# Building transposed image patches: pixel transposes on TensorE against a copied column layout placed by SBUF to SBUF transfers

**Profiler page.** The page is one execution under the profiler, slowest core; times in us unless marked ns, Lnnn a source line. Parts: engine busy times, 40 slices in busy tenths (PEclk is TensorE's granted clock), DMA queues, the critical chain, the costliest instruction groups (busy, mean ns, idle before and its releaser), DMA issues.

```text
span 1730.1 us, 42090 instructions
## 1 busy us (share of the span) xinstructions
PE 1644.1 (95%) x12912; PEld 1600.7 (93%) x12912; DVE 1397.9 (81%) x3478; ACT 1036.3 (60%) x2957; POOL 731.8 (42%) x1238
## 2 busy tenths in 40 slices
PE   5689999999999999999999999999999999999997
PEld 4589999999999999999999999999999999999986
DVE  3568889888888888888988888888888888888885
ACT  3356666666566665666665666666666666566653
POOL 0225345434444444444543534543444444444452
PEclk9789999999999999999999999999999999999999
DMA  5101111101111101111110111110111110111000
GB/s 157 31 4 46 43 38 44 43 10 44 43 38 44 44 21 32 44 39 42 44 34 18 44 43 38 44 43 11 44 43 38 44 44 21 31 44 41 12 16 21
DMA packets 31628, 66.05 MB, mean 38 GB/s; under 512 B 2892, under 2 KB 28658, under 8 KB 28914
## 3 DMA queue, kind: packets, MB, share of 16 engines
q1 hardware_dynamic: 31602, 65.72, 14.4%
HBM read 47.81 MB, written 17.89 MB: 38 GB/s over the span
## 4 chain that ended last, share of the span: by engine, by line
PE 73%; DVE 18%; issue 6%; ACT 2%; DMA 1%; POOL 0%; DVEq 0%; POOLq 0%; SPq 0%; ACTq 0%
PE feed_forward L620 14%; PE feed_forward L621 13%; PE attention L501 11%; PE attention L502 11%; PE attention L503 11%; DVE h_mid L1186 8%; PE transposing L555 4%; DVE z_norm L1206 3%; PE transposing L672 3%; PE transposing L595 3%; PE transposing L524 3%; PE transposing L547 2%; ACT tanh L951 2%; DVE hid L1229 1%; DVE patches_T_lo L1141 1%
## 5 line engine op out<-in xcount | busy, mean ns | idle before, releaser
L419 POOL TENSOR_TENSOR hid_T_lo<-hid,hid_T_hi 128x273 fp32r<-128x273 f32 x384 | 277.1, 734 | 272.2 <-ACT hid_T_hi L889 272.1
L1229 DVE TENSOR_TENSOR hid<-gated,feed_forward 128x273 f32<-128x273 f32 x384 | 166.2, 433 | 96.3 <-PE feed_forward L621 80.1
L620 PE MATMUL feed_forward<-z_T_hi,w_up_T_hi 128*128 128x274 f32 x768 | 228.6, 315 | 1.3 <-DVE gated L1220 1.3
L620 PE MATMUL feed_forward<-z_T_hi,w_gate_T_hi 128*128 128x274 f32 x768 | 220.4, 305 | 0.0
L389 POOL TENSOR_TENSOR minus_mean<-mean_var,minus_one 98x3 f32<-98x3 f32 x64 | 12.3, 192 | 475.9 <-DVE mean_var L1199 475.9
L621 PE MATMUL feed_forward<-z_T_lo,w_up_T_hi 128*128 128x274 f32 x768 | 210.4, 291 | 0.0
L621 PE MATMUL feed_forward<-z_T_lo,w_gate_T_hi 128*128 128x274 f32 x768 | 210.0, 290 | 0.0
L620 PE MATMUL feed_forward<-hid_T_hi,w_down_T_hi 128*128 128x274 f32 x768 | 203.6, 297 | 2.7 <-POOL hid_T_lo L419 2.7
L889 ACT ACTIVATE hid_T_hi<-hid 128x273 fp32r<-128x273 f32 x384 | 164.5, 428 | 65.3 <-DVE hid L1229 62.3
L621 PE MATMUL feed_forward<-hid_T_lo,w_down_T_hi 128*128 128x274 f32 x768 | 199.5, 290 | 0.0
L951 ACT ACTIVATE tanh<-feed_forward 128x273 f32<-128x273 f32 x384 | 151.8, 395 | 73.3 <-PE feed_forward L621 68.5
(11 more groups left out here) (123 smaller groups left out, 5260.7 us busy)
## 6 DMA issues: line engine op xcount, KB each, us to landing
raw_pixels<-in_x SPq DMA_DIRECT2D x32, 1176.0 KB
out_h<-result SPq DMA_DIRECT2D x64, 196.0 KB
h<-in_txt SPq DMA_DIRECT2D x64, 77.0 KB
out_h<-result SPq DMA_DIRECT2D x64, 77.0 KB
w_stage<-in_L_tok_W_embed SPq DMA_DIRECT2D x1, 768.0 KB, 10.1
result<-in_L_ffn_w_gate SPq DMA_DIRECT2D x1, 768.0 KB, 9.2
result<-in_L_ffn_w_up SPq DMA_DIRECT2D x1, 768.0 KB, 4.8
result<-in_L_ffn_w_down SPq DMA_DIRECT2D x1, 768.0 KB, 4.7
```

The costliest lines, as they stand in the source:

```text
L419: nc.gpsimd.tensor_tensor(hidT[1][:, c, 0:tokens], hid[HID(m_par, c)][:, :], hidT[0][:, c, 0:tokens].bitcast(F32), ALU.subtract).then_inc( ...
L620: nc.tensor.matmul(dst, weights[0], right[0], start=start, stop=False)
L1229: nc.vector.tensor_tensor(hid[HID(m_par, c)][:, :], ga[c % 2][:, :], fb[(2 * c + 1) % 3][:, 0:tokens], ALU.mult).then_inc(hid_done, 1)
```

**Old kernel.**

| | before |
|---|---|
| time, median of 3 runs | 1731.14 us (1730.51 to 1732.81) |
| profiled execution, span | 1730.1 us |
| PE busy | 1644.1 us, 95% |
| VectorE (DVE) busy | 1397.9 us, 81% |
| ScalarE (ACT) busy | 1036.3 us, 60% |
| GpSimd (POOL) busy | 731.8 us, 42% |
| share of the chain that ended last | PE 73%, DVE 18%, issue 6%, ACT 2%, DMA 1% |
| of it, "transposing L524" (the pixel transposes) | 3% |
| granted TensorE clock (fortieths of the span) | 0.7 and 0.8 of full speed in the second and third, 0.9 or more in all others |
| HBM traffic | 47.81 MB read, 17.89 MB written |

**Reference program.**

```python
patches = raw_pixels.reshape(B, C, 14, 16, 14, 16)
patches = patches.transpose(0, 2, 4, 1, 3, 5).reshape(B, 196, 768)
h = einsum('bnd,de->bne', patches, W_embed) + b_embed + pos_embed
h = concatenate([h, txt], axis=1)                     # 64 x 273 x 256
n = layernorm(h)
q, k, v = n @ Wq.T, n @ Wk.T, n @ Wv.T
y = softmax(q @ k.T) @ v + n
h = h + y / norm(y)
z = layernorm(h)
h = h + (silu(z @ wg.T) * (z @ wu.T)) @ wd.T          # w = w_int / 127
```

**Change tried.** The pixels are now loaded as 96 rows (image, channel, row within the patch; six transfers a pair, in pieces of 224 pixels). GpSimd copies them, in four chunks a pair, to `pixel_columns`, where each row holds for each of the 16 pixel columns its 196 patches side by side; the chunks stand in the odd slot. Five transfers per image place these columns on the 128 partitions of `patches_T_lo` (used as plain float32), a layout of six taps of 128 rows; `w_embed` is loaded in the same order. ScalarE then makes the high part and VectorE the low part in place, one instruction per image, in the even slot. The pixel transposes on TensorE, their splits out of PSUM and the reordering on ScalarE are gone. The transfers to place the columns are issued at the head of the even slot, ahead of the text load. The squares of `y` are now written to `z_norm`, and the second staging area of the weights lies over `y` and `z_norm`.

```diff
+    ROWS_IMG = channels * patch
+    TAPS = 6
+    CHUNKS = 4
+    PER_CHUNK = patch // CHUNKS
+    MOVES = ((0, 0, ROWS_IMG, 0, 0, TAPS), (ROWS_IMG, 0, ROWS_IMG, 0, TAPS, 2 * TAPS),
+             (2 * ROWS_IMG, 0, 2 * patch, 0, 2 * TAPS, patch),
+             (2 * ROWS_IMG, 2 * patch, 3 * patch, 4, patch - 4, patch - 2),
+             (2 * ROWS_IMG + patch, 2 * patch, 3 * patch, 4, patch - 2, patch))
...
+        def raw_columns(q):
+            return raw[:, :, :].rearrange("p g (q j) -> p j g q", j=patch)[:, PER_CHUNK * q:PER_CHUNK * (q + 1)]
+
+        def columns(q):
+            return col[:, PER_CHUNK * q:PER_CHUNK * (q + 1), :].rearrange("p a (g q) -> p a g q", q=grid)
...
+            def load_pixels(pair):
+                if above_zero(CHUNKS * pair):
+                    sp.wait_ge(col_set, CHUNKS * pair)
+                for bc in range(PAIR * channels):
+                    sp.dma_start(raw[bc * patch:(bc + 1) * patch, :, :],
+                                 x_img[bass.ds(pair * (PAIR * channels) + bc, 1)]).then_inc(px_loaded, 16)
+
+            def load_patches(pair):
+                sp.wait_ge(col_set, CHUNKS * (pair + 1))
+                for b in range(PAIR):
+                    for to, row, end, tap, j, j_end in MOVES:
+                        sp.dma_start(patT[1][to:to + end - row, b, tap:tap + j_end - j, :].bitcast(F32),
+                                     col[b * ROWS_IMG + row:b * ROWS_IMG + end, j:j_end, :]).then_inc(pat_loaded, 16)
...
             def slot(n, k, kind):
                 at = Slot(kind, k)
                 if kind in (SECOND, ODD):
-                    sp.wait_ge(px_moved, MOVES * (k + 1))
-                    sp.dma_start(raw[:, :], x_rows[bass.ds((k + 1) * px_rows, px_rows), :]
-                                 ).then_inc(px_loaded, 16)
+                    load_pixels(k + 1)
+                if kind == EVEN:
+                    load_patches(k + 1)
...
+            def set_columns(pair, q):                       # GpSimd
+                if q == 0:
+                    pool.wait_ge(pat_loaded, PAT_LOADED * pair)
+                    pool.sem_inc(pool_passed, 1)
+                if q == CHUNKS - 1:
+                    pool.wait_ge(embedded, DC * pair)
+                pool.wait_ge(px_loaded, PX_LOADED * (pair + 1))
+                pool.sem_inc(pool_passed, 1)
+                nc.gpsimd.tensor_copy(columns(q), raw_columns(q)).then_inc(col_set, 1)
...
                 if at.ff:                                   # GpSimd, odd slot
                     hid_lo(m, 0, 1)
+                if at.refill:
+                    set_columns(k + 1, 0)
+                if at.ff:
                     hid_lo(m, 0, 2)
+                if at.refill:
+                    set_columns(k + 1, 1)
                 inverse_norm(n)
...
                 inverse_std(1, n)
                 if at.ahead:
                     for t in range(T):
                         x_lo(n + 1, 0, t)
+                if at.refill:
+                    set_columns(k + 1, 2)
+                    set_columns(k + 1, 3)
...
-            def fill(j, pair, use, bank):                   # TensorE, six calls a pair
-                pe.wait_ge(px_moved, MOVES * pair + FILL_NEEDS[j])
-                lo, hi = FILL[j % 3]
-                if above_zero(use - 1):
-                    pe.wait_ge(tp_split, use - 1)
-                for g in range(lo, hi):
-                    src = pix[:, g, (j // 3) * HALF:(j // 3 + 1) * HALF]
-                    done = nc.tensor.transpose(tp[bank][:, (g - lo) * px_rows:(g - lo + 1) * px_rows], src,
-                                               ident[0:px_rows, 0:px_rows])
-                done.then_inc(transposed, 1)
...
-            def move_pixels(pair, step):                    # ScalarE, four calls a pair; fill_hi is gone too
...
+            def patches_hi(pair, b):                        # ScalarE
+                hi_part(patT[0][:, b], patT[1][:, b].bitcast(F32), pat_loaded, PAT_LOADED * (pair + 1), pat_hi)
...
                     tanh(m, 2)                              # ScalarE, even slot
                 if at.refill:
-                    move_pixels(k + 1, 3)
-                    fill_hi(3, at.use("fill3"), at.bank("fill3"))
+                    patches_hi(k + 1, 0)
                 weighed_hi(n, 0)
                 if at.ff:
                     hidden_hi(m, 1, 1)
                     tanh(m, 3)
                 weighed_hi(n, 1)
                 if at.refill:
-                    fill_hi(4, at.use("fill4"), at.bank("fill4"))
+                    patches_hi(k + 1, 1)
...
-            def fill_lo(j, his, bank):                      # VectorE, six calls a pair
...
+            def patches_lo(pair, b):
+                lo_part(patT[1][:, b], patT[1][:, b].bitcast(F32), patT[0][:, b], pat_hi, PAIR * pair + b + 1, pat_lo)
...
                 if at.refill:                               # VectorE, even slot
-                    fill_lo(4, at.his("fill4"), at.bank("fill4"))
+                    patches_lo(k + 1, 0)
                 if at.ff:
                     gate(m, 4)
                 for t in range(T):
                     add_attended(n, 0, t)
                 if at.refill:
-                    fill_lo(5, at.his("fill5"), at.bank("fill5"))
+                    patches_lo(k + 1, 1)
```

More of the change, by code:

```diff
@@ L59, in fusion_layer @@
     pairs = images // PAIR
[L60 to L64, removed]
-    HIDS = 4
-    MOVES = 4
-    x_rows = x.rearrange("b c (g i) w -> (b c g) (i w)", i=patch)
+    HIDS = 4
+    ROWS_IMG = channels * patch
[6 more added lines that the diff above has]
+             (2 * ROWS_IMG + patch, 2 * patch, 3 * patch, 4, patch - 2, patch))
+    px_rows = PAIR * ROWS_IMG
+    PX_LOADED = PAIR * channels * 16
+    PAT_LOADED = PAIR * len(MOVES) * 16
+    x_img = x.rearrange("b c (g i) w -> (b c) i g w", i=patch)
+    w_rows = w_embed.rearrange("(r j) d -> r j d", j=patch)
     out_rows = out.rearrange("b s d -> (b s) d")
@@ L153, in split @@
             return sb(name + "_hi", shape, F32R), sb(name + "_lo", shape, F32R)
[L156 to L159, removed]
+        raw = sb("raw_pixels", [px_rows, grid, side])
+        col = sb("pixel_columns", [px_rows, patch, patches])
+        patT = split("patches_T", [P, PAIR, TAPS, patches])
+        we = split("w_embed", [P, TAPS, dim])
         wqk = split("w_qk", [P, DC, dim])
@@ L179, in fusion_layer @@
         pT = split("probs_T", [half_rows, T, wide])
-        y = sb("y", [half_rows, T, dim])
-        ysq = sb("y_squared", [half_rows, T, dim])
+        yz_both = sb("y_z_norm", [P, 2, T, dim])
+        y, z = [yz_both[0:half_rows, i] for i in range(2)]
         h2_both = sb("h_mid", [P, 2, T, dim])
         h2 = [h2_both[0:half_rows, i] for i in range(2)]
-        z = sb("z_norm", [half_rows, T, dim])
         zT = split("z_T", [P, DC, wide])
@@ L294, in _ @@
         def _(sp):
-            sp.dma_start(raw[:, :], x_rows[0:px_rows, :]).then_inc(px_loaded, 16)
-            sp.dma_start(wstage[1][:, :].rearrange("p (c d) -> p c d", d=dim),
-                         w_embed.rearrange("(c p) d -> p c d", p=P)).then_inc(w_loaded[3], 16)
+            def load_pixels(pair):
[10 more added lines that the diff above has]
+                                     col[b * ROWS_IMG + row:b * ROWS_IMG + end, j:j_end, :]).then_inc(pat_loaded, 16)
+            load_pixels(0)
+            for to, row, end, tap, j, j_end in MOVES:
+                sp.dma_start(wstage[1][to:to + end - row, :].rearrange("p (a d) -> p a d", d=dim)
+                             [:, tap:tap + j_end - j, :], w_rows[row:end, j:j_end, :]).then_inc(w_loaded[3], 16)
+            load_patches(0)
+            load_pixels(1)
             for par in range(2):
@@ L426, in _ @@
                 x_lo(0, 0, t)
+            for q in range(CHUNKS):
+                set_columns(1, q)
             def odd_slot(k, kind):
@@ L514, in transpose_group, with embed @@
                 done.then_inc(transposed, 1)
-            def fill(j, pair, use, bank):
-                pe.wait_ge(px_moved, MOVES * pair + FILL_NEEDS[j])
-                lo, hi = FILL[j % 3]
-                if above_zero(use - 1):
-                    pe.wait_ge(tp_split, use - 1)
-                for g in range(lo, hi):
-                    src = pix[:, g, (j // 3) * HALF:(j // 3 + 1) * HALF]
-                    done = nc.tensor.transpose(tp[bank][:, (g - lo) * px_rows:(g - lo + 1) * px_rows], src,
-                                               ident[0:px_rows, 0:px_rows])
-                done.then_inc(transposed, 1)
-            def embed(f, patches_ready):
-                if patches_ready is not None:
-                    pe.wait_ge(tp_split, patches_ready)
-                dst = ab[2][:, 0:PAIR * patches].rearrange("p (b s) -> p b s", b=PAIR)
[L533 to L538, removed]
+            def embed(f, pairs_ready):
+                if pairs_ready is not None:
+                    pe.wait_ge(pat_lo, PAIR * pairs_ready)
```

(40 more changed lines are left out.)

73 lines of the change are left out of this document (17 added, 56 removed).

**Outcome.** Slower: a run takes 17.2% more time than it did.

The changed kernel takes 2028.63 us (median of 4 runs, 2027.22 to 2030.36) against 1730.83 us for the kernel before: 1.172 times as long (95% interval 1.170 to 1.174), 298 us slower.

The account below looks back on a forecast made before the run. TensorE was taken to set the pace in the steady part. From 1731 us, 70 us of transposes go, 38 us of TensorE waits and 4 us in the start come: 1703 us, range 1655 to 1765 us, chance of faster 0.66.

Parts of the forecast that it names:

- TensorE sets the pace, and 28 transposes less give 2.3 us a pair, about 70 us: Steady part: TensorE is busy 95% of the span; dropping 28 pixel transposes a pair saves 2.3 us, about 70 over 31 pairs.
- VectorE stays about even: 2.7 us against 3.3 us a pair: VectorE's patch splits: two of 1176 elements at 1.14 ns per element make 2.7 us, against 3.3 us before.
- the longer VectorE instructions: Steady part: together with the later hand-over they make TensorE wait 1 to 1.5 us a pair, about 38 us.
- The columns land 6 to 7 us after they are ready: Hand-over to the even slot: placing 1.2 MB takes some 6 to 7 us, scaled from 768 KB in 4.8 us.
- 1 to 1.5 us of TensorE waits a pair: Steady part: TensorE waits from the later hand-over and longer VectorE instructions, about 38 us in all.
- The named way to be slower: Columns land 4 us late and chunks delay one_over_norm and h_mid: TensorE waits over 3 us a pair, about 1765 us.
- The start: Start of the kernel, before the steady pairs: 3 to 5 us more, entered in the sum as 4.

**Why the prediction was wrong.**

The forecast was 1703 us, likelier faster than slower, in a range of 1655 to 1765 us. Measured were 2028.6 us against 1730.8 us. The main cause of the outcome is where the change put its new work. GpSimd's copies run beside VectorE's z_norm, and VectorE's new low parts of the patches beside other work of GpSimd; both are VectorE instructions that read and write SBUF only, and they stand still meanwhile. In parallel with that, the columns reach their readers late, since SyncE needs 7.4 us to issue their ten transfers. With the same copies, transfers and splits in other places, where the copies no longer meet z_norm and are done sooner and the first low part meets less of GpSimd's work, the kernel took 1772.0 us: 257 of the 298 us are a matter of place and order. The remaining 41 us go with the new scheme in the best place that was tried.

- **"TensorE sets the pace, and 28 transposes less give 2.3 us a pair, about 70 us."** True of the kernel before, where TensorE held 73% of the chain. It was not so in the changed kernel, where it holds 11% and waits about 8 us a pair: what leaves an engine's queue counts only as long as that engine sets the pace. Nowhere did the gain show as a shorter time; even the best arrangement had 52.3 us a pair against 51.3.
- **"VectorE stays about even: 2.7 us against 3.3 us a pair."** This step failed. The price of 1.14 ns per element came from an instruction in the start, when GpSimd was idle. It is right there: in GpSimd's idle time the split takes 1.36 to 1.38 us. Beside GpSimd's x_norm and hid_T_lo it takes 4.24 us; both together take 5.4 us a pair. Moving the first one behind the three additions, where it meets less of GpSimd's work (1.70 us in the mean of both), and nothing else, took 55 us off.
- **The z_norm was not in the sum at all.** This is a term that was put at nothing; "the longer VectorE instructions" were named, but without a price and without z_norm. The prediction asked what the chunks do to whoever waits for GpSimd, and not what they do to an engine that does not wait for them. In the odd slot the three z_norm instructions went from 2.29 to 5.18 us, all of it in the third, which ended 0.15 us after the last chunk; TensorE's wait for them went from 17.4 to 97.6 us over the whole run. In the kernel before, three copies next to z_norm that nothing needs, 1.1 us each, cost 33 us.
- **"The columns land 6 to 7 us after they are ready."** The chunks were sized well (1.53 us; up to 1.7 was said). The hand-over was undersized: from the last chunk it is 9.1 us to ScalarE's start on the placed columns and 9.6 us to the text, of which 7.42 us are SyncE's issuing. The prediction scaled bytes from one large load (in proportion, 1176 KB by 768 KB in 4.8 us would have been 7.4 us and not 6 to 7) and gave no price to issuing ten transfers one after the other, at 0.59 us each in the median, with little regard to their size (24.5 to 220.5 KB).
- **"1 to 1.5 us of TensorE waits a pair."** It is about 7 us more than before, and the clock adds to it. The granted clock, 1.00 in the steady part before, is 0.94 on average after: behind many of its waits of 1.4 to 3.7 us, though not behind each, TensorE falls to the lower of its two levels, 1.2 GHz, for 3 to 7 us, in which back-to-back 274-column matmuls start every 0.23 us and not every 0.13 us. That is some 3.6 us a pair that the prediction did not have. In the arrangement that took 1772.0 us, with waits of at most 1.9 us, the clock was 0.99 and most of this part was gone.
- **The named way to be slower** (columns 4 us late, one_over_norm held up by the chunks, 1765 us) was a real one: ScalarE waits 2.2 us for the columns in the pair shown, and VectorE 1.4 us a pair for one_over_norm. It was undersized, 1765 us against 2028.6, and lacked what is named above: z_norm, the split and the clock.
- **The start** was put at 3 to 5 us and is 16 us: the placed columns are ready to be split at 24.2 us there, where the first transposed group was at 14.5 us. That is 9.7 of the 16 us; the rest was not assigned.

Neither of the two delays could be seen by removing it alone. With the last two chunks held back until z_norm was written the kernel took 2029.7 us; with the text ahead of the placing transfers and the high parts later it took 2048.5 us; with both it took 1854.7 us. The reading that fits is that from z_norm and from the columns a path leads to the same even slot, and the later of the two sets it. Together the two edits also let the split of the patches fall into GpSimd's idle time (1.38 us), so that the 174 us are not the two delays alone. How the 257 us divide among z_norm, the split, the hand-over, one_over_norm and the clock stays open.

That VectorE and GpSimd exclude each other is what the Trainium skill states, in "SBUF — State Buffer", section "SBUF: two separate sides": a VectorE instruction with two SBUF inputs (against a GpSimd instruction that reads SBUF) or in a mode that uses both of its ports shares a port pair with GpSimd as "an exclusive lock, not a bandwidth split". The trace agrees: the split has two SBUF inputs and is stretched from 1.36 to 4.24 us, while `hid`, which reads PSUM for one of its inputs, takes 0.41 to 0.44 us everywhere. Where the trace goes further: an instruction of VectorE is not always let in when one of GpSimd ends. Two z_norm instructions came through where one x_split_lo followed another, but the third stood still over the end of the last x_split_lo and of the first chunk, and ended behind the second chunk, 3.71 us long in place of 0.40 alone. Why it got in at one change and not at the other stays open.

On the price of a transfer, the Trainium skill has about 50 ns for the issuing sequencer and a small, variable time for making descriptors, in "DMA: Bandwidth & Descriptors", section "Anatomy of one DMA — SWDGE (gpsimd) path", for transfers issued by GpSimd. That section is not about transfers issued by SyncE. For those the trace shows 0.59 us of issuing for a placing transfer in the median, and 0.3 us for a text load or a store; here the measurement decides.

**What to carry to other kernels.**

Before moving work to an engine with idle time, look at what the other engines run in that very stretch: a GpSimd copy can cost VectorE its whole length in an instruction such as z_norm or the low part of the patches, which work from SBUF to SBUF, and costs next to nothing where VectorE reads PSUM. A stretched instruction counts as busy and not as waiting, so compare the mean duration of unchanged instructions before and after. Take the price of an instruction from a row with the same neighbours, and count a transfer by its issuing as well as its bytes, in the order of its queue. If removing one delay gains nothing, look for what the removed wait turned into before the theory is dropped: here two delays in parallel gave +1 and +20 us alone, and -174 us together.

**What the runs showed of the hardware.**

- A z_norm instruction (SBUF to SBUF, one tensor in) takes 0.40 us while GpSimd idles. Beside GpSimd it ended 0.14 to 0.16 us after a GpSimd instruction did: after 0.81 us beside one x_split_lo (0.73 to 0.80 us), in the kernel before too, after 3.71 us over an x_split_lo and two chunks, after 5.10 us over an x_split_lo and three chunks. None of these GpSimd instructions had a gap before the next. VectorE got in between two x_split_lo, but neither between x_split_lo and a chunk nor between two chunks; with a gap of 0.17 us between two copies it got in.
- The low part of the patches (two SBUF tensors in) takes 1.36 us while GpSimd idles, and 4.24 us when five GpSimd instructions in a row ran beside it, ending 1.2 us after the last. Not stretched were `hid` (one input in PSUM, 0.41 to 0.44 us) and the statistics `bn`, though these work from SBUF to SBUF (0.40 to 0.43 us). GpSimd was not stretched: two chunks took 2.94 us beside z_norm and 3.07 us when they waited for it.
- SyncE needs 0.59 us in the median to issue a transfer from SBUF to SBUF (0.54 to 1.5 us), of 24.5 to 220.5 KB, 0.49 us for one of 196 KB in pieces of 224 pixels, and 0.3 us for a load of text.
- Many of TensorE's waits of 1.4 to 3.7 us in the changed kernel were followed by 3 to 7 us at 1.2 GHz (clock 0.94 of full speed), but not each: one of 2.2 us that ended at 1052 us was not; with the copies clear of z_norm and one_over_norm, and waits of at most 1.9 us, the clock stayed at 0.99.
